# Statistics of a norm read from PSUM ahead of the copy, and three dummy products fewer

### What is the reference?

```
def group_norm(x, weight, bias, groups=32, eps=1e-5):
    xg = x.reshape(b, groups, c // groups, h, w)
    mean = xg.mean(axis=(2, 3, 4), keepdims=True)
    var = xg.var(axis=(2, 3, 4), keepdims=True)
    xg = (xg - mean) * jax.lax.rsqrt(var + eps)
    return xg.reshape(b, c, h, w) * weight[None, :, None, None] + bias[None, :, None, None]
...
# attention: keys, queries and values are 1x1 products of group_norm(x),
# and the input x is added to its result at the end
```

### Which lines change?

The statistics are taken of the six PSUM banks, each as soon as it is transposed, instead of X5. ScalarE's copy of a bank now waits for the statistic of the same bank. The six statistics no longer wait for the copies; the writes of XN do. The dummy products ahead of the keys are 13 instead of 16.

```diff
-        rep_copied, q_scaled_p, ms_sb = sem("rep_copied"), sem("q_scaled_p"), sem("ms_sb")
+        rep_copied, q_scaled_p, ms_sb, x5_seen = sem("rep_copied"), sem("q_scaled_p"), sem("ms_sb"), sem("x5_seen")
...
-        WARM = (5, 2, 12, 9, 6, 6, 9, 9, 2, 11, 6, 4, 14, 9, 2, 8, 16, 3, 3, 6)
+        WARM = (5, 2, 12, 9, 6, 6, 9, 9, 2, 11, 6, 4, 14, 9, 2, 8, 13, 3, 3, 6)
...
-            def stats(j):
-                dve.wait_ge(x5_a, 2 * (j // 2) + 2)
-                return dve.bn_stats(gn6[:, 6 * j:6 * j + 6], X5[:, px(j)])
-
-            for j in range(CH - 1):
-                stats(j)
-            done(stats(CH - 1))
+            for j in range(CH):
+                dve.wait_ge(x5_ps, j + 1)
+                src = ps[:, j, :].rearrange("p (r k s) -> p r k s", r=4, k=4)
+                dve.bn_stats(gn6[:, 6 * j:6 * j + 6], src[:, :, :, 0:HALF]).then_inc(x5_seen, 1)
+            dve.wait_ge(x5_seen, CH)
             dve.bn_aggr(gn2, gn6).then_inc(gn_var, 1)
...
             for c in range(CH):
+                dve.wait_ge(x5_a, 2 * (c // 2) + 2)
                 dve.tensor_scalar(XN[:, px(c)], X5[:, px(c)], gns[:, 1:2], gnb[:, 0:1], ALU.mult, ALU.add).then_inc(xn_ready, 1)
...
             for j in range(CH):
-                act.wait_ge(x5_ps, j + 1)
+                act.wait_ge(x5_seen, j + 1)
                 w = j % 2
                 src = ps[:, j, :].rearrange("p (r k s) -> p r k s", r=4, k=4)
                 act.activation(x5[:, j // 2, :, :, HALF * w:HALF * (w + 1)], src[:, :, :, 0:HALF], ACT.Identity).then_inc(x5_a, 1)
```

### Where does the old version spend its time?

The page is one execution under the profiler, slowest core; times in us unless marked ns, Lnnn a source line. Parts: engine busy times, 40 slices in busy tenths (PEclk is TensorE's granted clock), DMA queues, the critical chain, the costliest instruction groups (busy, mean ns, idle before and its releaser), DMA issues.

```text
span 264.1 us, 8714 instructions
## 1 busy us (share of the span) xinstructions
PE 234.2 (89%) x3972; PEld 166.1 (63%) x3972; DVE 172.2 (65%) x310; ACT 125.4 (47%) x225; POOL 19.0 (7%) x17
## 2 busy tenths in 40 slices
PE   7989999999899999889998999899999877949950
PEld 6668666766565689877687982238688654623510
DVE  2976674966667775774145322566689878775974
ACT  2752004557713225514144326985657978541344
POOL 9400000100000003000000000000000000003320
PEclk9999999999999999998999555999999999897995
DMA  7940000150000100000000000000000000000004
GB/s 239 343 102 5 2 5 4 21 212 2 2 2 2 42 4 2 2 0 2 4 2 2 0 0 2 2 0 2 2 0 2 2 4 0 2 0 2 1 0 179
DMA packets 3444, 7.98 MB, mean 30 GB/s; under 512 B 592, under 2 KB 1872, under 8 KB 3280
## 3 DMA queue, kind: packets, MB, share of 16 engines
q1 hardware_dynamic: 3408, 7.43, 8.7%
HBM read 6.24 MB, written 1.18 MB: 28 GB/s over the span
## 4 chain that ended last, share of the span: by engine, by line
PE 70%; DVE 11%; ACT 10%; issue 5%; DMA 2%; POOLq 0%; SPq 0%; DVEq 0%; ACTq 0%
PE ps L537 10%; PE ps L428 10%; PE ps L762 5%; PE ps L747 5%; PE ps L778 3%; PE ps L966 3%; PE ps L806 3%; PE ps L792 3%; PE ps L875 2%; PE ps L695 2%; PE ps L903 2%; PE ps L463 2%; PE ps L858 2%; PE ps L433 2%; DMA arena<-x 2%
## 5 line engine op out<-in xcount | busy, mean ns | idle before, releaser
L428 PEld LDWEIGHTS ps<-pack 128*128 128x128 f32 x296 | 36.9, 202 | 7.2 <-issue 5.9
L428 PE MATMUL ps<-pack 128*128 128x128 f32 x296 | 40.7, 292 | 0.6 <-DVE arena L1037 0.6
L537 PE MATMUL ps<-arena,folded 32*64 32x288 f32 x768 | 26.2, 406 | 0.1
L537 PEld LDWEIGHTS ps<-arena,folded 32*64 32x64 f32 x768 | 17.1, 130 | 5.8 <-issue 0.8
L1538 ACT ACTIVATE row_boxes<-ps 128x768 f32<-128x768 f32 (+1 forms) x21 | 18.1, 906 | 0.0
L419 POOL TENSOR_TENSOR arena<-arena,bufs 128x288 f32<-128x288 f32 x8 | 6.4, 794 | 144.2 <-ACT bufs L1551 144.2
L1294 DVE SCALAR_TENSOR_TENSOR arena<-row_boxes,arena 128x768 f32<-128x768 f32 (+1 forms) x11 | 11.9, 1079 | 6.1 <-ACT row_boxes L1538 6.1
L762 PE MATMUL ps<-pack,arena 50*128 50x106 f32 x128 | 14.3, 416 | 0.8 <-DVE arena L208 0.8
L762 PEld LDWEIGHTS ps<-pack,arena 50*128 50x128 f32 x128 | 14.1, 308 | 1.1 <-DVE arena L208 1.1
L1535 ACT ACTIVATE arena<-ps 128x768 f32<-128x768 f32 (+1 forms) x11 | 10.0, 908 | 9.0 <-PE ps L875 5.2
L1493 ACT ACTIVATE arena<-ps 128x424 f32<-128x424 f32 x28 | 12.5, 542 | 2.5 <-PE ps L778 2.4
(11 more groups left out here) (239 smaller groups left out, 441.1 us busy)
## 6 DMA issues: line engine op xcount, KB each, us to landing
pack<-pack_dram SPq DMA_DIRECT2D x1, 1450.0 KB, 6.0
x_in<-x SPq DMA_DIRECT2D x16, 72.0 KB, 6.5
out<-arena SPq DMA_DIRECT2D x3, 384.0 KB, 2.4
arena<-x SPq DMA_DIRECT2D x1, 768.0 KB, 4.6
pack<-pack_dram SPq DMA_DIRECT2D x1, 737.0 KB, 7.2
pack<-pack_dram SPq DMA_DIRECT2D x1, 560.0 KB, 5.7
arena<-x SPq DMA_DIRECT2D x1, 384.0 KB, 5.1
pack<-pack_dram SPq DMA_DIRECT2D x1, 320.0 KB, 5.8
```

The costliest lines, as they stand in the source:

```text
L428: pe.matmul(ps[:, at, 0:P], operand, operand, start=True, stop=True)
L537: ins = pe.matmul(ps[64 * e:64 * e + 64, 4 * f + c, 0:STRIP], CW[q, g, tap].rearrange("p w m -> p (w m)"), src, start=(at == 0), stop=(at ...
```

### What were the times without the change?

| | |
|---|---|
| time, median of 3 | 267.63 us (265.91 to 267.75) |
| profiled execution | 265.84 us, its span 264.1 us |
| TensorE busy | 234.2 us (89%) |
| VectorE busy | 172.2 us (65%) |
| ScalarE busy | 125.4 us (47%) |
| mean granted clock of TensorE | 0.93 |
| chain that ended last | TensorE 70%, VectorE 11%, ScalarE 10%, issue 5% |

### What did the forecast say?

The prediction took the chain of waits to run through VectorE, not TensorE. Terms of -0.75 + 0.15 and up to +0.4 us gave 0.2 to 0.6 us earlier, likeliest 0.45 us: 267.1 us, range 265.2 to 268.4.

### Faster or slower?

Change in run time: -0.8%.

The changed kernel took 265.50 us (median of 20 executions, 263.17 to 270.58), the kernel before 267.60 us (median of 20, 265.62 to 269.14). The ratio is 0.992, with a 95% interval of 0.9895 to 0.9945; the medians are 2.1 us apart, 0.8%. The ratio leaves out the executions over 1.5% above the fastest of their own kernel, six of the new 20 and none of the old 20, so it flatters the change a little. The means of all 20 are 266.03 and 267.30 us, 1.3 us apart.

What follows compares the result with a forecast made beforehand.

Steps and rivals of the forecast that it cites:

- Main cause: Ahead of the first normalized chunk: the change takes ScalarE's 0.84 us of copies out from ahead of VectorE's statistics.
- Earlier start: First statistic on VectorE: starts at about 188.7, when VectorE's last copy of the stage before ends, some 0.75 us earlier.
- Slower reads from PSUM: Six statistics on VectorE: reading PSUM at a pitch of up to 0.55 us, against 0.48 us now, costs up to 0.4 us.
- Copies behind the statistics: ScalarE after the last statistic: the square root waits for the last copy (0.49 us, aggregation 0.33 us), returning 0.15 us.
- Dummy products bring nothing by themselves: TensorE ahead of the keys: three fewer make it idle 0.7 us earlier, no gain; gap grows from 0.5 to about 0.75 us.
- The clock as the way to the other side: Keys on TensorE: longer gap drops the clock to 0.50 for some 6 us, about 270.3 us; slower by over 1%: 0.07.

### Why was the prediction right, and where a size was off?

The prediction was 267.1 us, range 265.2 to 268.4, with a gain of 0.45 us as the likeliest. The time, 265.50 us, lies in the range but near its lower end, and the gain in this stretch was about twice the forecast. That it lies in the range is partly luck: by the forecast's own terms at most 0.6 us could go, which gives 267.0 us, and no term of it reaches down to 265.2 us. The measured 2.1 us between the medians is 0.86 us in the stretch of the change and some 1.2 us that the forecast had no step for.

- **Main cause.** The forecast was that the wait of the statistics for ScalarE's copies is what goes. That is what happened: with two waits put back so that the copies run first again, everything else of the change kept, the kernel took 267.74 us (ratio 1.0004) and the stretch from the first product of the stage before to the first normalized chunk 8.77 us; changed it is 7.89 us, before the change 8.75 us. The order is worth 0.86 us there.
- **Earlier start, put at 0.75 us.** Measured against the start of VectorE's last copy, the first statistic started 1.51 us behind it before (189.48 less 187.97) and 0.60 us after (188.84 less 188.24): 0.91 us. The forecast let the statistic start when the copy ended, at 188.66 us, which would have been 0.82 us and was taken as 0.75; it started 0.09 us before the end of that copy's row.
- **Slower reads from PSUM, put at up to 0.4 us.** This term was mis-sized. Six statistics took 2.88 us against 2.86 us before. The length of one was estimated well, 456 ns and some 100 ns more against 550 ns measured. The pitch, the time from one start to the next, was allowed to grow to 0.55 us; it stayed at 0.48 us, as the rows overlap. The Trainium skill, in "VectorE: DVE Perf Modes", section "The TRN2 errata — SBUF-src ops pay a fixed extra latency per instruction", gives a fixed cost of 120 cycles for a read from PSUM against 58 from SBUF, at 0.96 GHz; by that page each statistic would take an estimated 65 ns longer. The traces show 550 against 544 ns, and they decide.
- **Copies behind the statistics, put at 0.15 us.** This term was mis-sized too. The square root stood behind the last copy in ScalarE's order, but it started at 192.14 us while that copy's row ends at 192.25. From the start of the aggregation to that of the square root it was 0.38 us against 0.35 us: 0.03 us.
- **The sum.** It is 0.91 less 0.02 less 0.03, or 0.86 us, above the forecast of 0.2 to 0.6 us. The 0.41 us between 0.86 and the likeliest 0.45 us are 0.16 us of earlier start, 0.13 us of slower reads (0.15 us at the likeliest, 0.02 measured) and 0.12 us of copies. All three come, for the greater part, from letting an instruction begin only when the row before it on its engine had ended.
- **Dummy products bring nothing by themselves.** Right as said: removed alone from the kernel before they left the stretch at 8.75 us and the median at 267.44 us, and only TensorE's idle time grew, to 1.19 us. But kept with the new order, the 16 ended last ahead of the keys and held them back by 0.27 us. Removing them lets the earlier chunk be used; the prediction did not see that. It followed from its small sum: TensorE's gap of 0.52 us ahead of the keys would have outlasted a gain of 0.45 us, but not one of 0.86 us. For the same reason the gap, forecast to grow to about 0.75 us, shrank to 0.33 us.
- **The clock as the way to the other side.** The forecast gave a small chance to a fall of TensorE's clock behind the gap ahead of the keys. With 0.33 us of idle time there, and even with the 1.19 us of the dummies removed alone, the granted clock stayed 1.00 from 192 to 200 us, so the 270.3 us did not come. The row that the forecast named for such a fall, 146 to 150 us at 0.50, has TensorE busy all 4 us; the idle time lies ahead of it (busy 1.39 of the 2 us from 140 to 142 at a clock of 1.00). The price of some 3 us was not put to the test.
- **What stays open.** The medians differ by 2.1 us and the stretch accounts for 0.86 us. Means over all executions, none left out, are 266.00 us (32 of the changed kernel) and 267.40 us (55 of the kernel before), 1.4 us apart, with a 95% interval of 0.7 to 2.1 us by resampling; 0.86 us lies inside. The times of the kernel before gather near 265.9, 267.6 and 269.1 us, and a median jumps between such steps. Two profiles of the changed kernel, 0.02 us apart at 224.7 us, end 2.1 us apart since TensorE's clock stayed at 0.50 longer in one (12 dummy products of 5.19 against 3.71 us); with the old order and fewer dummy products the same 12 took 5.07 us, so the long end isn't a matter of the order alone. But the rest of the gain goes along with the clock: the mean granted clock of an execution has a median of 0.937 over 44 executions with the new order (12 of them with all 16 dummies) and of 0.926 over 57 with the old one. A straight-line fit of time by clock and order over these 101 leaves 0.7 us (0.3 to 1.2) to the order itself, an estimate that fits the 0.86 us. Whether the new order brings the higher clock, and by what, isn't settled.

### What carries over to other kernels?

When a statistic waits for a copy of data that already stands in PSUM, take it from PSUM and let the copy follow; compare the two chains, for the copies may end last then (here 2.82 against 2.88 us, nearly even, so that shortening one of the two alone should bring little, which wasn't tried). Cut filler products together with the wait that they fill: alone they brought nothing, left in place they ate 0.27 us of the gain. Where the clock makes steps of 1 to 2 us, judge a change of under 1 us by its stretch in the trace, counted from an event ahead of it, and not by two medians alone.

### What did the runs show of the hardware?

- VectorE's statistics of 384 float32 elements took 550 ns from PSUM, read as 16 pieces of 24 elements, and 544 ns from a plain range in SBUF; six in a row took 2.88 and 2.86 us.
- ScalarE copies following VectorE's statistics bank by bank ran almost as fast as unhindered: 2.82 against 2.67 us for six.
- The Trainium skill, in "PSUM — Partial Sum Buffer", section "PSUM bank collisions raise a hardware error", says that two engines must not reach one bank in the same partitions at the same time, reads included. It is the reason for which each copy has to wait for its statistic. No run here shows the collision itself.
- Program parts that no edit touched took different times. The dummy products behind the third long run of products on line 537 began, by the chain of waits, at 52.30 and 52.29 us in the two profiles of the changed kernel and at 53.09 us in that with the new order and 16 dummies, against 51.41 us before, 51.51 us with fewer dummies alone and 51.34 us with the copies put back ahead. The first product on line 481, which waits for a load, explains 0.26 us of it in the changed kernel (6.13 against 5.87 us), but nothing in the kernel with 16 dummies, where it began at 5.79 us. Why is not known.
